# Two blocks of ScalarE's work moved across the step boundary: the second half's query blocks and the first convolution taps

## The chip, the cores and the metric

The kernel runs on one core of one Trainium2 chip. The metric is the device time of one execution in microseconds (us); lower is better. Each engine of the core runs its own instruction stream in the order in which it is written, and streams wait for each other by semaphores. TensorE does the matmuls, VectorE and GpSimd the elementwise work, ScalarE activations and copies, and SyncE issues most DMAs.

## The reference

An mLSTM block with a short convolution, then causal attention over the batch axis, then a mixture of experts with top 2 of 8, on x of shape 4 x 32 x 32 x 128 (4 batches of 1024 tokens, 128 channels), all in float32. Cut to what matters here:

```python
up = xs @ W_up.T
x_m, z = (up[..., :INNER], up[..., INNER:])
xp = jnp.pad(x_m, ((0, 0), (K - 1, 0), (0, 0)))
x_conv = conv_b + sum((xp[:, k:k + S, :] * conv_w[:, 0, k] for k in range(K)))
x_act = jax.nn.silu(x_conv)
q = jnp.einsum('bsnd,nod->bsno', xa, Wq).reshape(B, S, INNER)   # k alike, v from x_m
...
Cmat = jnp.einsum('bhid,bhjd->bhij', qh, kh) * D                # D: decay, causal
h_cell = jnp.einsum('bhij,bhjd->bhid', Cmat / (norm + EPS), vh)
...
h = hn + skip * x_act
h = h * jax.nn.silu(z)
out = h @ W_down.T
...
Q = jnp.tanh(jnp.einsum('tnd,ed->tne', H, fc_w) + fc_b)         # attention
e = jnp.einsum('tne,e->tn', Q, score_w)
```

INNER is 256 (8 heads of 32), the convolution has K = 4 taps, and the attention's T axis is the 4 batches.

## The kernel before, in words

The 1024 tokens are cut into T = 8 chunks of 128, and each chunk holds all 4 batches. The first part of the kernel (to about 400 us) is a loop of 8 steps, written out in full for each engine by a function `step(t)`. Step t does the mLSTM of chunk t: the eight products n = 0 to 7 (two halves f of the heads by four batches b), each an exponential, a score product, a multiplication and a product with the values. Between them stand pieces of other chunks: k, v, gates and queries of chunk t+1 (`qkv`, `gate_inputs`, `q_copy`), the up product and the convolution of chunks t+2 and t+3, the attention of chunks t-2 and t-3, the routing of chunks t-3 and t-4. After the loop comes a drain, then the experts in rounds, then the sum and the store. The order on each engine is written out by hand.

The pieces that matter here, by the names in the code and in the rows:

- `head(t, n)` on TensorE writes the exponents of product n into pA[n % 2] (L923, L924, L926) and the scores into pS[n % 2] (L931). `exps(t, n)` on ScalarE writes D from pA (L586). `weigh(t, n)` on VectorE writes PT = pS x D (L1365). `values(t, n)` on TensorE adds the product of PT and vext into pO (L950). `head(t, n)` waits until exps(t, n-2) has run.
- The scores of a half f need its queries spread into blocks: `q_diagonal(t, f)` on ScalarE copies qT into the diagonal blocks of qbd2[t % 2] by four copies of 32 rows (L561; in the rows w, since the buffer shares its memory with w1 and w2). The four products of the second half (n = 4 to 7) wait for q_diagonal(t, 1).
- `first_tap(t, f)` on ScalarE starts the convolution of chunk t (L491, into cacc); `conv` on VectorE adds the other three taps (L1306), and `silu_x(t)` on ScalarE makes xact (L506). A first tap waits for the silu of the chunk before, since they share cacc.
- `up(t, 2, ...)` on TensorE writes z into the two PSUM banks of pG (L862), and `silu_z(t)` on ScalarE reads them into sz (L512). All products outside pA, pS and pO take the two banks of pG in turn, in an order fixed by a list (class `Ring`); who takes a bank waits until its last reader is done. The next to take the bank of the first z half, from step 2 on, is the attention product `attn_fc(t-2)` (L975). Behind it stand the logits (L996), head(t+1, 1), the product with the state, and `attn_score` (L982), which needs ScalarE's tanh (`attn_tanh`, L628, into qat).
- On VectorE, `softmax_in` (from L1444) reads the scores of attention, then come `attn_bias` (L1438), the norms of the second half, weigh(t, 1), and the new state (`new_state`, L1374). The first of the products for k of chunk t+1 (L872) takes a bank that the new state has read. ScalarE's `attn_rows` (L603) waits for attn_bias.
- `out_copy(t, f)` (L593) copies pO, `square` (L598) squares it for the norm. The product with the state of the next half waits for that copy.
- ScalarE changes its function table twice a step (L734 for silu and tanh, L746 for exp and ln).

Of the kernel before, what the change touches and what calls it, by code (L numbers as in the profile page):

```python
# [31 lines left out]
T = S // P  # L32
# [3 lines left out]
HALVES = INNER // P  # L36
# [71 lines left out]
def block_kernel(nc, a, out):  # L108
    ctx = ExitStack()
    with ctx:  # L110
# [8 lines left out]
        def sem(name):  # L119
            if name not in sems:  # L120
                sems[name] = ctx.enter_context(nc.semaphore(name))
            return sems[name]
# [223 lines left out]
        def arrived(eng, t, name):  # L346

            bank, n = use(t, name)
            eng.wait_ge(sem(f"general{bank}_written"), n + 1)
            return pG[bank], sem(f"general{bank}_read")  # L350

        def taken(eng, t, name):

            bank, n = use(t, name)
            eng.wait_ge(sem(f"general{bank}_read"), n + 1)
# [6 lines left out]
        def after(eng, name, count):  # L362

            if count > 0:
                eng.wait_ge(sem(name), count)
# [93 lines left out]
        def _(act):  # L459
# [26 lines left out]
            def first_tap(t, f):  # L486

                taken(act, t, f"xm{f}")
                act.wait_ge(sem("halo_moved"), 2 * t + f + 1)
                after(act, "xact_ready", 2 * t)  # L490
                nc.scalar.activation(cacc[:, f], xm2[t % 2][:, f, :, 0:P], ACT.Identity, bias=vecs[:, 0, f:f + 1],  # L491
                                     scale=convw[:, f, 0:1]).then_inc(sem("tap0_done"), 1)

            def xm_copy(t, f):
                bank, read = arrived(act, t, f"xm{f}")
                if t > 1:
                    act.wait_ge(sem("halo_moved"), 2 * (t - 1) + f + 1)
                nc.scalar.activation(xm2[t % 2][:, f, :, CONV - 1:], bank[:, :].rearrange("p (b i) -> p b i", b=B),
                                     ACT.Copy).then_inc(read, 1)

            def silu_x(t):
                after(act, "scores_ready", NH * (t - 1))
                after(act, "sx_ready", t - 1)
                for f in range(HALVES):
                    act.wait_ge(sem("conv_done"), 2 * t + f + 1)
                    nc.scalar.activation(xact2[t % 2][:, f], cacc[:, f], ACT.Silu).then_inc(sem("xact_ready"), 1)  # L506
# [48 lines left out]
            def q_diagonal(t, f):  # L555
                if t == 1 and f == 0:
                    act.wait_ge(sem("blank_made"), 1)
                taken(act, t, f"q{f}")
                for h in range(HPH):
                    rows = slice(DH * h, DH * h + DH)  # L560
                    nc.scalar.activation(qbd2[t % 2][rows, f, :, h, :], qT[rows, f], ACT.Copy).then_inc(  # L561
                        sem("diagonal_made" if h == HPH - 1 else "copied_part"), 1)
# [12 lines left out]
            def gtok_copy(t):  # L575
                bank, read = arrived(act, t, "gtok")
                after(act, "norm_taken", 2 * (t - 1))
                nc.scalar.activation(gtok2[t % 2][:, 0].rearrange("p b h -> p (b h)"), bank[:, 0:BH],
                                     ACT.Copy).then_inc(sem("gscale_ready"), 1)
                nc.scalar.activation(gtok2[t % 2][:, 1].rearrange("p b h -> p (b h)"), bank[:, BH:2 * BH],  # L580
                                     ACT.Copy).then_inc(read, 1)

            def exps(t, h):
                act.wait_ge(sem("exponents_ready"), NH * t + h + 1)
                after(act, "weighted", NH * t + h - 1)
                nc.scalar.activation(D[:, h % 2].rearrange("p b i -> p (b i)"), pA[h % 2][:, :], ACT.Exp  # L586
                                     ).then_inc(sem("decay_ready"), 1)
# [8 lines left out]
            def square(t, f):  # L596
                act.wait_ge(sem("half_copied"), 4 * t + 2 * f + 2)
                nc.scalar.activation(dsq[:, f], osb[:, f, :, :, 0:DH], ACT.Square).then_inc(sem("dsq_done"), 1)  # L598

            def attn_rows(s):  # L600
                act.wait_ge(sem("bias1_made"), s + 1)
                for b in range(B):
                    nc.scalar.activation(hnm2[s % 2][:, b, :], x12[s % 2][:, b, :], ACT.Identity, bias=nb1[:, b:b + 1],  # L603
                                         scale=rs1[:, b:b + 1]).then_inc(sem("h1_ready"), 1)
# [16 lines left out]
            def attn_turned(s):  # L621
                bank, read = arrived(act, s, "hnT")
                nc.scalar.activation(hnmT[:, :, :].rearrange("p b i -> p (b i)"), bank[:, :], ACT.Copy
                                     ).then_inc(read, 1)
# [6 lines left out]
            def attn_exp(s):  # L631
                act.wait_ge(sem("wat_ready"), s + 1)
                nc.scalar.activation(wat[:, :, :], wat[:, :, :], ACT.Exp).then_inc(sem("wat_exp"), 1)
# [6 lines left out]
            def route_exp(s):  # L640
                act.wait_ge(sem("pex_ready"), s + 1)
                nc.scalar.activation(pex[:, :, :], pex[:, :, :], ACT.Exp).then_inc(sem("pex_exp"), 1)
# [21 lines left out]
            gate_exps(0)  # L664
            exps(0, 0)
            gtok_copy(0)
            for f in range(HALVES):
                xm_copy(2, f)

            def step(t):  # L670
                now, nxt = t < T, t + 1 < T
                one, two, three, four = 0 <= t - 1 < T, 0 <= t - 2 < T, 0 <= t - 3 < T, 0 <= t - 4 < T
                if now:
                    exps(t, 1)
                if 0 < t and t + 2 < T:
                    for f in range(HALVES):
                        first_tap(t + 2, f)
                if two:
                    attn_rows(t - 2)
                if three:  # L680
                    attn_exp(t - 3)
                if now:
                    exps(t, 2)
                if two:
                    attn_turned(t - 2)
                if now:
                    q_diagonal(t, 1)
                if t == 0:
                    silu_x(1)
                    nc.scalar.preload_act_table_set("natural_log_exp_and_others")  # L690
                    for f in range(HALVES):
                        first_tap(2, f)
                if now:
                    exps(t, 3)
                if nxt:
                    qkv(t + 1, 0)
                if four:
                    route_exp(t - 4)
                if now:
                    exps(t, 4)  # L700
                if nxt:
                    qkv(t + 1, 1)
                    qkv(t + 1, 2)
                if four:
                    send_rows(t - 4)
                if now:
                    out_copy(t, 0)
                    square(t, 0)
                if nxt:
                    qkv(t + 1, 3)  # L710
                if now:
                    exps(t, 5)
                if nxt:
                    gate_inputs(t + 1)
                    q_copy(t + 1)
                    q_diagonal(t + 1, 0)
                if now:
                    exps(t, 6)
                if t + 3 < T:
                    xm_copy(t + 3, 0)  # L720
                if three:
                    route_rows(t - 3)
                if now:
                    exps(t, 7)
                if nxt:
                    gate_exps(t + 1)
                if three:
                    rows_turned(t - 3)
                if t + 3 < T:
                    xm_copy(t + 3, 1)  # L730
                if nxt:
                    exps(t + 1, 0)
                if now:
                    nc.scalar.preload_act_table_set("silu_and_others")  # L734
                if nxt:
                    gtok_copy(t + 1)
                if now:
                    out_copy(t, 1)
                    square(t, 1)
                    silu_z(t)  # L740
                if t + 2 < T:
                    silu_x(t + 2)
                if two:
                    attn_tanh(t - 2)
                if now or two:
                    nc.scalar.preload_act_table_set("natural_log_exp_and_others")  # L746

            for t in range(T):
                step(t)
# [1285 lines left out]
```

## Time and profile before

| | |
|---|---|
| median of 3 runs | 641.89 us (638.5 to 642.31) |
| the profiled execution | 641.89 us, its span 640.1 us |
| ScalarE busy | 366.2 us, 57% of the span |
| TensorE busy (matmuls) | 525.4 us, 82% |
| VectorE busy | 460.4 us, 72% |
| granted TensorE clock, mean | 0.904 |

The span is what the trace covers; the time of the profiled execution is a little longer. Rows of the trace give a start and a duration in us; what stands in brackets at the end of a row is the time for which the engine was idle before it, and the instruction on another engine that ended this wait. PE is TensorE, PEld its weight load, ACT ScalarE, DVE VectorE, POOL GpSimd. The table above gives shares of the whole span, while steps, drain and experts have different limits; the ends of two steps lie some 35 to 47 us apart.

### The profile page before, as it was taken

The page shows a single profiled execution, that of the slowest core. Times are in us where ns is not written, and L with a number is a line of the kernel's source. Part 1 is how long each engine was busy: PE and PEld are TensorE (multiplying, and loading weights), DVE is VectorE, ACT ScalarE, POOL GpSimd, SP SyncE. Part 2 cuts the span into 40 slices and gives each one's busy share as a digit, 9 for nine tenths or more (in the row PEclk, how much of TensorE's full clock was granted, in tenths as well). Part 3 has the DMA queues.
Part 4 walks back from the last instruction along what each step waited for, and adds up shares of the span by engine and source line. Part 5 has one row for each costly group of instructions (what it writes and reads, how often), then busy time and mean ns, then how long its engine had stood idle before and what let it go on. Part 6 is the DMA issues. An engine that isn't in the chain of part 4 may idle for free.

```text
span 640.1 us, 12706 instructions
## 1 busy us (share of the span) xinstructions
PE 525.4 (82%) x3372; PEld 407.0 (64%) x3373; DVE 460.4 (72%) x1466; ACT 366.2 (57%) x924; POOL 281.3 (44%) x289
## 2 busy tenths in 40 slices
PE   4568999999999989989889998543578999999940
PEld 3444757657666667566566666432368999999940
DVE  8625667776777879979968696878665677776726
ACT  5166767676585785776666855434244555555620
POOL 7711025232251253654544627556663444445430
PEclk9569999999999999999899979555599999999985
DMA  6000000000000000000000503201132222222219
GB/s 166 33 2 0 1 0 1 2 1 0 1 2 1 1 1 14 21 1 19 17 1 18 149 1 104 76 19 34 47 103 67 61 63 68 64 62 60 74 53 347
DMA packets 34574, 28.08 MB, mean 44 GB/s; under 512 B 6823, under 2 KB 30265, under 8 KB 34528
## 3 DMA queue, kind: packets, MB, share of 16 engines
q1 hardware_dynamic: 24288, 16.45, 9.2%
q0 software_dynamic: 4352, 8.47, 3.7%
q10 hardware_dynamic: 5888, 2.62, 1.4%
q8 instruction: 21, 0.34, 0.2%
q14 instruction: 25, 0.20, 0.1%
HBM read 16.36 MB, written 11.67 MB: 44 GB/s over the span
## 4 chain that ended last, share of the span: by engine, by line
PE 44%; DVE 22%; issue 9%; ACT 9%; DMA 7%; SPq 4%; POOL 4%; DVEq 1%; POOLq 0%; ACTq 0%
PE pO L1191 6%; PE pO L950 4%; PE pS L931 4%; PE pS L1178 3%; DVE x_tok L1470 3%; PE pA L1178 3%; ACT w L561 3%; PE pG L862 2%; PE pG L892 2%; PE pO L940 2%; DVE cacc L1306 2%; DVE PT L1365 2%; DMA ktok<-expert_out 2%; PE pG L872 2%; DMA expert_out<-yT,vext 1%
## 5 line engine op out<-in xcount | busy, mean ns | idle before, releaser
L950 PEld LDWEIGHTS pO<-vext,PT 128*128 128x128 f32 x512 | 64.3, 193 | 23.5 <-DVE PT L1365 16.0
L950 PE MATMUL pO<-vext,PT 128*128 128x33 f32 x512 | 65.2, 272 | 6.3 <-DVE PT L1365 6.3
L931 PE MATMUL pS<-w,xact 128*128 128x512 f32 x128 | 67.4, 609 | 0.0
L785 ACT ACTIVATE sz<-pA,b1f 128x128 f32<-128x128 f32 x144 | 41.2, 369 | 43.5 <-PE pA L1178 43.5
L1933 POOL TENSOR_TENSOR rs<-rs,mhalf 128x4 f32<-128x4 f32 x16 | 16.4, 1024 | 104.2 <-DVE rs L1483 55.2
L1933 POOL TENSOR_TENSOR var<-var,mhalf 128x16 f32<-128x16 f32 x16 | 49.2, 3075 | 29.1 <-DVE var L1397 29.1
L1941 POOL DMA_INDIRECT expert_rows<-xrow,slot x48 | 49.1, 1024 | 25.0 <-issue 11.5
L785 ACT ACTIVATE sx<-pS,b1f 128x128 f32<-128x128 f32 x144 | 41.2, 368 | 31.1 <-PE pS L1178 31.1
L586 ACT ACTIVATE D<-pA 128x512 f32<-128x512 f32 x64 | 38.1, 595 | 34.3 <-PE pA L926 33.8
L2000 POOL DMA_INDIRECT expert_out<-yT,vext x36 | 35.4, 982 | 49.2 <-DVE yT L1784 48.9
L1365 DVE TENSOR_TENSOR PT<-pS,D 128x512 f32<-128x512 f32 x64 | 44.0, 687 | 9.3 <-ACT D L586 7.1
L2000 POOL DMA_INDIRECT expert_out<-yT,vs x36 | 35.8, 995 | 27.5 <-DVE yT L1784 19.5
L1764 DVE TENSOR_SCALAR osb<-pG,lngbT 128x128 f32<-128x128 f32 x72 | 29.5, 410 | 25.2 <-PE pG L1168 19.7
L1306 DVE SCALAR_TENSOR_TENSOR cacc<-xm,convw,cacc 128x512 f32<-128x512 f32 x48 | 39.4, 820 | 6.4 <-ACT cacc L491 5.1
L561 ACT ACTIVATE w<-qT 32x512 f32<-32x512 f32 x64 | 39.9, 624 | 1.2
L1927 POOL TENSOR_TENSOR KVm<-KV,headmask 128x1056 f32<-128x1056 f32 x7 | 16.9, 2415 | 53.3 <-PE pO L940 53.3
L1191 PE MATMUL pO<-w,sz 128*128 x288 | 38.1, 275 | 0.1
L1191 PE MATMUL pO<-w,sx 128*128 x288 | 38.1, 275 | 0.0
L862 PE MATMUL pG<-xT,wupT 128*128 128x512 f32 x64 | 36.9, 696 | 0.5 <-issue 0.5
L1780 DVE TENSOR_TENSOR qpT<-pO,b2b 128x128 f32<-128x128 f32 x72 | 20.8, 289 | 22.5 <-PE pO L1191 21.8
L1191 PEld LDWEIGHTS pO<-w,sz 128*128 128x128 f32 x288 | 35.0, 192 | 0.3 <-issue 0.3
L1191 PEld LDWEIGHTS pO<-w,sx 128*128 128x128 f32 x288 | 35.0, 192 | 0.2 <-issue 0.2
(345 smaller groups left out, 1391.9 us busy)
## 6 DMA issues: line engine op xcount, KB each, us to landing
vs<-expert_rows SPq DMA_DIRECT2D x36, 65.0 KB, 1.9
vext<-expert_rows SPq DMA_DIRECT2D x36, 65.0 KB, 1.8
x_tok<-in_x SPq DMA_DIRECT2D x8, 256.0 KB, 5.7
w<-in_L_ffn_W SPq DMA_DIRECT2D x8, 256.0 KB, 4.8
w<-in_L_ffn_W SPq DMA_DIRECT2D x1, 2048.0 KB, 10.5
xT<-expert_out SPq DMA_DIRECT2D x4, 512.0 KB, 5.1
out<-x_tok ACTq DMA_DIRECT2D x8, 256.0 KB, 6.6
expert_rows<-xrow,slot POOLq DMA_INDIRECT x48, 2.4
```

Source lines behind the costliest of these rows:

```text
L561: nc.scalar.activation(qbd2[t % 2][rows, f, :, h, :], qT[rows, f], ACT.Copy).then_inc(sem("diagonal_made" if h == HPH - 1 else "copied_par ...
L785: nc.scalar.activation(hidT[u % 2][:, k, :], bank[:, ROWS * (k % 2):ROWS * (k % 2 + 1)], ACT.Gelu, bias=b1f[:, u % WBUFS, k:k + 1]).then_i ...
L862: mm(bank[:, :], wupT[:, lo + f, :], xT[:, :, P * t:P * t + P], start=True, stop=True).then_inc(written, 1)
L931: mm(pS[n % 2][:, :], xact2[t % 2][:, f, b, :], qbd2[t % 2][:, f, b].rearrange("p h i -> p (h i)"), start=True, stop=True).then_inc(sem("s ...
L950: last = mm(pO[b // 2][:, o:o + DE], PT[:, n % 2, h, :], vext2[t % 2][:, b, HPH * f + h, :], start=False, stop=True, skip_group_check=True)
L1178: last = mm(bank[:, ROWS * (k % 2):ROWS * (k % 2 + 1)], w1f[u % WBUFS][:, P * k:P * k + P], xeT[:, u % WBUFS, :], start=True, stop=True)
L1191: last = mm(o, hidT[u % 2][:, k, P * j:P * j + P], w2[:, bass.ds(e, 1), k, :].rearrange("p e c -> p (e c)"), start=(k == 0), stop=(k == FK ...
L1306: v.scalar_tensor_tensor(cacc[:, f], xm2[t % 2][:, f, :, k:k + P], convw[:, f, k:k + 1], cacc[:, f], ALU.mult, ALU.add).then_inc(sem("tap_ ...
L1365: v.tensor_tensor(PT[:, h % 2].rearrange("p b i -> p (b i)"), pS[h % 2][:, :], D[:, h % 2].rearrange("p b i -> p (b i)"), ALU.mult).then_i ...
L1933: g.tensor_tensor(ap, ap, mhalf[:, 0:n], ALU.pow).then_inc(sem(done), 1)
L1941: g.indirect_dma_start(xs, bass.IndirectOffsetOnAxis(slots[side(s)][:, k, b:b + 1].bitcast(U32), 0), xrows[side(s)][:, b, k, :], None).the ...
L2000: g.indirect_dma_start(y2, bass.IndirectOffsetOnAxis(xin[u // 4][:, u % 4, j, C + 1:C + 2].bitcast(U32), 0), yout[:, u % OUTS, j, :], None ...
```

## The change

Both moves are in ScalarE's order alone.

- q_diagonal(t, 1) stood in the middle of step t, between attn_turned(t-2) and exps(t, 3). It now stands at the end of step t-1, right behind gtok_copy(t) and ahead of out_copy(t-1, 1), and for chunk 0 ahead of the loop, before the two xm copies.
- first_tap(t+2, f) stood at the start of step t, right behind exps(t, 1). It now stands at the very end of step t-1, behind the table load for exp. Only the taps of chunks 3 to 7 move.

```diff
@@ ahead of the loop
             gate_exps(0)
             exps(0, 0)
             gtok_copy(0)
+            q_diagonal(0, 1)
             for f in range(HALVES):
                 xm_copy(2, f)
@@ in step(t)
                 if now:
                     exps(t, 1)
-                if 0 < t and t + 2 < T:
-                    for f in range(HALVES):
-                        first_tap(t + 2, f)
                 if two:
                     attn_rows(t - 2)
@@
                 if two:
                     attn_turned(t - 2)
-                if now:
-                    q_diagonal(t, 1)
                 if t == 0:
                     silu_x(1)
@@
                 if nxt:
                     gtok_copy(t + 1)
+                    q_diagonal(t + 1, 1)
                 if now:
                     out_copy(t, 1)
                     square(t, 1)
@@
                 if now or two:
                     nc.scalar.preload_act_table_set("natural_log_exp_and_others")
+                if t + 3 < T:
+                    for f in range(HALVES):
+                        first_tap(t + 3, f)
```

ScalarE at the end of step 3, from the gtok copies to the first exponential of step 4 behind the table load, before the change (w2 is the query-block buffer, osb the copy of pO, qat the tanh):

```order
L580 ACTIVATE gtok0<-pG0 128x32
L593 ACTIVATE osb<-pO0 128x264
L593 ACTIVATE osb<-pO1 128x264
L598 ACTIVATE dsq<-osb 128x512
L512 ACTIVATE sz<-pG1 128x512
L512 ACTIVATE sz<-pG0 128x512
L506 ACTIVATE xact1<-cacc 128x512 x2
L628 ACTIVATE qat<-pG1,fcb 128x512
L746 ACT_TABLE_LOAD
L586 ACTIVATE D<-pA1 128x512
L491 ACTIVATE cacc<-xm0,vecs,convw 128x512 x2
```

And with the change, the same place on ScalarE:

```order
L580 ACTIVATE gtok0<-pG0 128x32
L561 ACTIVATE w2<-qT 32x4x128 x4
L593 ACTIVATE osb<-pO0 128x264
L593 ACTIVATE osb<-pO1 128x264
L598 ACTIVATE dsq<-osb 128x512
L512 ACTIVATE sz<-pG1 128x512
L512 ACTIVATE sz<-pG0 128x512
L506 ACTIVATE xact1<-cacc 128x512 x2
L628 ACTIVATE qat<-pG1,fcb 128x512
L743 ACT_TABLE_LOAD
L491 ACTIVATE cacc<-xm0,vecs,convw 128x512 x2
L586 ACTIVATE D<-pA1 128x512
```

The four block copies came in ahead of the copy of pO, and the two first taps now stand ahead of the exponential.

ScalarE in the middle of step 4, before the change:

```order
L603 ACTIVATE hnm0<-x10,nb1,rs1 128x128 x4
L633 ACTIVATE wat<-wat 128x16
L586 ACTIVATE D<-pA0 128x512
L623 ACTIVATE hnmT<-pG0 128x512
L561 ACTIVATE w2<-qT 32x4x128 x4
```

With the change, from the same instruction on:

```order
L603 ACTIVATE hnm0<-x10,nb1,rs1 128x128 x4
L633 ACTIVATE wat<-wat 128x16
L586 ACTIVATE D<-pA0 128x512
L623 ACTIVATE hnmT<-pG0 128x512
L586 ACTIVATE D<-pA1 128x512
```

The four block copies are gone from there, and the next exponential follows at once.

TensorE at the end of step 3, the same before and with the change:

```order
L862 MATMUL pG1<-xT,wupT 128x512
L862 MATMUL pG0<-xT,wupT 128x512
L975 MATMUL pG1<-hnmT,fcwT 128x512
L996 MATMUL pG0<-wr,xtT 128x8 x4
L923 MATMUL pA1<-pick,g30 128x512
L924 MATMUL pA1<-cexp0,negunit 128x512
L926 MATMUL pA1<-maskneg,ident_b 128x512
L931 MATMUL pS1<-w2,xact0 128x512
L940 MATMUL pO0<-KVm,qpT 128x132 x2
L940 MATMUL pO1<-KVm,qpT 128x132 x2
L982 MATMUL pG1<-scw,qat 128x1 x4
```

Nothing moved here; the attention product L975 takes the bank pG1 that ScalarE's first sz instruction reads.

## Rows read from the trace of the kernel before

**Rows 1.** The page, part 1: busy time of each engine (share of the span) and instructions.

```profile
PE 525.4 (82%) x3372; PEld 407.0 (64%) x3373; DVE 460.4 (72%) x1466; ACT 366.2 (57%) x924; POOL 281.3 (44%) x289
```

**Rows 2.** ScalarE by line, shapes apart: count, busy us, mean ns, idle before.

```profile
L561 ACT ACTIVATE w<-qT 32x512 f32<-32x512 f32 x64 | 39.9, 624 | 1.2
```

**Rows 3.** The chain that ended last, 200 to 260 us: start, us, what.

```profile
222.59 1.28 ACT L734
```

**Rows 4.** ScalarE in order of time, step 3 into step 4: start, us, instruction [idle].

```profile
224.06 0.68 ACT L593 ACTIVATE osb<-pO 128x264 f32<-128x264 f32 x2
225.31 1.09 ACT L512 ACTIVATE sz<-pG 128x512 f32<-128x512 f32 x2
227.33 0.68 ACT L628 ACTIVATE qat<-pG,fcb 128x512 f32<-128x512 f32 x1
229.32 0.60 ACT L586 ACTIVATE D<-pA 128x512 f32<-128x512 f32 x1
229.82 1.51 ACT L491 ACTIVATE cacc<-xm,vecs,convw 128x512 f32<-128x512 f32 x2
231.98 1.65 ACT L603 ACTIVATE hnm<-x,nb,rs 128x128 f32<-128x128 f32 x4 [0.66 <-DVE nb L1438]
236.81 2.57 ACT L561 ACTIVATE w<-qT 32x512 f32<-32x512 f32 x4
```

**Rows 5.** TensorE in order of time, the same stretch.

```profile
223.78 1.98 PE L862 MATMUL pG<-xT,wupT 128*128 128x512 f32 x4
225.94 1.12 PE L975 MATMUL pG<-hnmT,fcwT 128*128 128x512 f32 x2 [0.18 <-ACT sz L512]
230.12 0.95 PE L982 MATMUL pG<-scw,qat 128*128 128x1 f32 x8
240.22 0.48 PE L872 MATMUL pG<-kg,xact 128*128 128x144 f32 x2 [1.53 <-DVE KV L1374]
```

**Rows 6.** VectorE in order of time, steps 3 and 4.

```profile
184.54 1.05 DVE L1446 TENSOR_TENSOR_SCAN emax<-esc 128x4 f32<-128x4 f32 x1
...
231.10 0.16 DVE L1444 COPY esc<-pG 128x4 f32<-128x4 f32 x1 [3.02 <-PE pG L982]
231.30 0.17 DVE L1446 TENSOR_TENSOR_SCAN emax<-esc 128x4 f32<-128x4 f32 x1
234.00 0.68 DVE L1365 TENSOR_TENSOR PT<-pS,D 128x512 f32<-128x512 f32 x1
```

**Rows 7.** Waits of TensorE, 60 to 400 us: in total, times, longest.

```profile
PEld pG L975 <- ACT sz L512: 6.5, 6, 2.0
...
PE pG L872 <- DVE KV L1374: 5.6, 6, 1.5
```

**Rows 8.** TensorE in step 0, in order of time.

```profile
72.30 0.51 PE L872 MATMUL pG<-kg,xact 128*128 128x144 f32 x2 [0.64 <-ACT xact L506]
```

**Rows 9.** ScalarE in steps 1 and 2, in order of time.

```profile
102.56 0.60 ACT L586 ACTIVATE D<-pA 128x512 f32<-128x512 f32 x1
...
141.86 0.60 ACT L586 ACTIVATE D<-pA 128x512 f32<-128x512 f32 x1
```

**Rows 10.** VectorE in steps 1 and 2, in order of time.

```profile
104.47 0.68 DVE L1365 TENSOR_TENSOR PT<-pS,D 128x512 f32<-128x512 f32 x1
...
145.02 0.68 DVE L1365 TENSOR_TENSOR PT<-pS,D 128x512 f32<-128x512 f32 x1
```

**Rows 11.** ScalarE at the end of step 5.

```profile
318.27 0.60 ACT L512 ACTIVATE sz<-pG 128x512 f32<-128x512 f32 x1 [0.52 <-PE pG L862]
```

**Rows 12.** TensorE at the end of step 5.

```profile
319.68 1.08 PE L975 MATMUL pG<-hnmT,fcwT 128*128 128x512 f32 x2
```

**Rows 13.** TensorE in step 3, in order of time.

```profile
188.87 1.08 PE L950 MATMUL pO<-vext,PT 128*128 128x33 f32 x8 [1.23 <-DVE PT L1365]
```

**Rows 14.** Two stretches: us, TensorE busy (instructions), granted clock, DMA share, GB/s.

```profile
190.00:193.00 3.00, 3.00 (x9) 0.51 0.00 0
240.00:243.00 3.00, 2.77 (x32) 1.00 0.01 3
```

## The prediction

> **What bounds the kernel now.** I read the page first. No engine is full over the whole span [rows 1], and ScalarE, the only engine whose order changes, is among the less busy ones. That average says nothing about a wait, so I went to the eight steps of the first part (about 60 to 400 us), where all the moved instructions lie, and there to the order in time of three engines across the end of step 3 and the first half of step 4. TensorE runs the two z products until 225.76 and starts the attention product at 225.94, after a wait of 0.18 us for sz, that is for ScalarE [rows 5]. On ScalarE the table load, the two gtok copies, the copy of pO, its square and sz then follow one another without a gap, and sz begins at 225.31 [rows 4]; the chain that ended last runs through this stretch of ScalarE, from its table load at 222.59 [rows 3]. Behind the attention product comes the tanh, and then the score product, for which VectorE sits idle 3.02 us until 231.10 [rows 5, 6]. From there VectorE works without a pause through the new state, and TensorE waits 1.53 us for that at 240.22 [rows 5]. So within a step the bound goes ScalarE (table load to sz), TensorE (attention product to score), VectorE (softmax to new state), TensorE. ScalarE is critical at the end of a step, and slack in the middle: it waits 0.66 us for VectorE before the hnm rows at 231.98, and its four query-block copies from 236.81 end at 239.38, before TensorE can begin the next k product at 240.22 [rows 4, 5].
>
> **The change part by part.** Two things move on ScalarE. None is added or dropped: the 64 block copies of 624 ns stay 64 [rows 2], and the first taps 16. Nothing on another engine moves, no DMA is issued by what moves, and the table loads are as many as before.
>
> First, the four copies that make the second half's query blocks of step t+1 (2.57 us in a row, [rows 4]) go from the middle of step t+1 to the end of step t, ahead of the copy of pO, the square, sz, the silu of x and the tanh. Second, the two first taps (1.51 us, [rows 4]) go from behind the second exponential of a step to ahead of it. What waits behind the block copies: TensorE for sz's bank (the attention product writes into it), VectorE for the copy of pO and the square, TensorE's product with the state (for pO to be copied), then ScalarE's own tanh, table load and the second exponential of the next step. That one comes 2.57 + 1.51 = 4.08 us later than now.
>
> End of step 3. sz now begins at 225.31 and would begin at 227.88. Its first half is done some 0.6 us later, so the attention product starts at about 228.5 in place of 225.94: 2.6 us of new idle time on TensorE, with nothing ahead of it to fill that, since TensorE's order is fixed. The product with the state has slack: pO's copy ends at 224.74 and would end at 227.31, while that product comes after attention, logits and a head, so behind 229. The tanh keeps its place behind the attention product (it starts at 227.33 now and would at 229.9). The score is 2.6 us later, so VectorE's 3.02 us wait becomes about 5.6. The second exponential ends at 229.92 and would end at 234.00; the multiplication that wants it stands on VectorE at 234.00 now and moves to 236.6 with the score [rows 4, 6]: the 4.08 us have cover there, and the taps cost nothing. Were the score not late, that cover would be just used up. The middle of step 4 gives nothing back, since the 2.57 us that leave ScalarE there were ahead of a wait for TensorE, which waits for VectorE. Step 4 costs 2.6 us.
>
> The same pattern stands at the ends of steps 2, 3, 4 and 6; the weight load of the attention product waited for sz 6 times, up to 2.0 us [rows 7]. That is 2.6 us each, except at the end of step 2: there VectorE's scan at 184.54 took 1.05 us against 0.17 us in step 4, beside a GpSimd multiplication [rows 6], and TensorE waits 1.23 us for VectorE soon after [rows 13]. Being later than that GpSimd work takes 0.9 us off: 1.7 us. At the end of step 5 TensorE is late: sz begins at 318.27 after 0.52 us idle [rows 11], so it could have begun at 317.75 and now would at 320.32; its first half ends at 320.9 and the attention product, at 319.68 now, moves by 1.2 us [rows 12].
>
> Ends of steps 0 and 1. There is no attention product yet, and the state product has just enough room (0.1 us late). What counts is the second exponential, 4.08 us later: in step 1 it ends at 103.16 and would end at 107.24, and VectorE's multiplication at 104.47 moves by 2.8 us; in step 2 it ends at 142.46 and would at 146.54, against 145.02: 1.5 us [rows 9, 10]. TensorE's next values product stands directly behind each of them.
>
> Step 0 gains. The block copies of step 0 go ahead of the copies of xm, where ScalarE waits anyway, and the silu of step 1 comes 2.57 us earlier; the 0.64 us that TensorE waits for it go [rows 8]. More is not to be had there: 0.6 us.
>
> Sum: -0.6 + 2.8 + 1.5 + 1.7 + 2.6 + 2.6 + 1.2 + 2.6 = 14.4 us. Nothing is given back after step 7, whose own order at its end is unchanged.
>
> **The clock.** This is the term that no row settles. After a wait of 1.23 us at 188.87 [rows 13] the granted clock was 0.51 from 190 to 193 us, the lower of its two levels (1.2 GHz), with TensorE busy all the 3 us [rows 14]: about 1.5 us lost. After a wait of 1.53 us at 240.22 [rows 5] it did not fall: 1.00 from 240 to 243 us [rows 14]. Five of the new waits are of 2.6 to 2.8 us (in step 1 and at the ends of steps 2, 3, 4 and 6); that of step 2 takes the place of the wait in step 3 that has its fall already, so four new falls at most, 4 x 1.5 = 6 us, and at least none. They are longer than either wait in these rows, and the two rows point in opposite ways, so I take half, 3 us. A rule speaks for the upper end: the Trainium skill, "TensorE: Matmul & The Clock Gate", section "HAM oscillation — how this bites in real kernels", says that waits between bursts of matmuls can drop the array to its low clock again and again, so that each burst starts slow; by it the sum would be 14.4 + 6 = 20.4 us. By the wait at 240.22 alone it would be 14.4.
>
> The profiled run took 641.89 us with a span of 640.1, so 1.8 us lie outside the span; it is also the median of the three times. 641.9 + 14.4 + 3 = 659.3, so **659 us**.
>
> **The rivals.** (a) The clock falls at every new wait, and for longer than in rows 14: 14.4 + 6 = 20.4, or 26 if a fall costs twice as much; 662 to 668 us. For it: the new waits are longer than the one that was followed by a fall. Against: 1.53 us without one. (b) Absorbed: VectorE gets ahead while TensorE waits, and TensorE's later waits in the same step (1.53 us and smaller ones, about 2.3 us in all in step 4, as an estimate) shrink, so that a step costs 0.3 us and only steps 1 and 2 cost: 641.9 - 0.6 + 2.8 + 1.5 + 5 x 0.3 = 647 us. Against it: VectorE's work up to the new state stands behind the score, which is late too. (c) Faster: ScalarE in the middle of the step is the real holder of the k product, and the wait for the new state that the profile names is a wait for ScalarE's copies. Then up to the 5.6 us of those six waits [rows 7] go, with 0.6 in step 0, if at the same time the attention product's bank came free early enough, which decides: 641.9 - 6.2 = 635.7 us. Against: sz follows the block copies in one queue. That the change does not do what it says is excluded by the order of the instructions.
>
> **How the numbers follow.** Forecast (the wait at the attention product, with none to two or three falls of the clock, 654 to 662 us): 0.62. (a) 0.18. (b) 0.10, of which half within 1%. (c) 0.04. A partial cover of another kind, 0.06, half of it within 1%. A change of 1% is about what a measurement of this kernel tells from none. Slower by over 1% (above 648.3): 0.88, within 1% 0.09, faster 0.03. The range reaches from the absorbed case to long falls of the clock: 648 to 668.
>
> **What would show it.** In the changed profile TensorE's wait for sz before the attention product should read 2 to 3 us at the ends of steps 2, 3, 4 and 6 and about 1 us at step 5; VectorE's waits for the score 5 to 6 us in place of 3.02; ScalarE's idle time before hnm and before the k copies larger. In step 1 the multiplication should wait over 2 us for the second exponential. The wait of 0.64 us in step 0 should be gone. The forecast is wrong if TensorE's idle time does not grow by some 14 us between 60 and 400 us, or if it grows in the middle of the steps.

## The result, and the profile after

| | before | with the change |
|---|---|---|
| median | 642.1 us (638.5 to 642.89, 4 runs) | 671.13 us (666.02 to 673.18, 4 runs) |
| ratio | | 1.0452, 95% interval 1.0379 to 1.0525 |
| profiled execution | 641.89 us, span 640.1 | 671.59 us, span 669.8 |
| granted TensorE clock, mean | 0.904 | 0.883 |

The change makes the kernel 29 us slower. Slower was forecast, by 17 us, with a range that ended at 668: the measured time lies outside it.

The page of the changed kernel first; it answers to [rows 1]:

```profile
PE 543.4 (81%) x3372; PEld 418.4 (62%) x3373; DVE 457.8 (68%) x1466; ACT 366.5 (55%) x924; POOL 282.5 (42%) x289
```

TensorE's matmuls are busy 18 us more for the same instructions: some of them ran at the low clock. No other engine has more to do.

ScalarE of the changed kernel, end of step 3 and start of step 4, answering to [rows 4] (start, us, instruction, idle time before it and who ended it):

```profile
231.66 2.57 ACT L561 ACTIVATE w<-qT 32x512 f32<-32x512 f32 x4
234.25 0.67 ACT L593 ACTIVATE osb<-pO 128x264 f32<-128x264 f32 x2
...
237.73 0.69 ACT L628 ACTIVATE qat<-pG,fcb 128x512 f32<-128x512 f32 x1
238.44 1.28 ACT L743 ACT_TABLE_LOAD   x1
239.73 1.52 ACT L491 ACTIVATE cacc<-xm,vecs,convw 128x512 f32<-128x512 f32 x2
241.16 0.57 ACT L586 ACTIVATE D<-pA 128x512 f32<-128x512 f32 x1
245.50 1.65 ACT L603 ACTIVATE hnm<-x,nb,rs 128x128 f32<-128x128 f32 x4 [3.77 <-DVE nb L1438]
...
250.50 0.60 ACT L586 ACTIVATE D<-pA 128x512 f32<-128x512 f32 x1
```

The four block copies stand ahead of the copy of pO, the square and sz. The second exponential (241.16) is behind the taps. The hnm rows wait 3.77 us in place of 0.66, and the exponential at 250.50 follows at once where the block copies had been: the slack in the middle of the step has grown by what was taken out of it.

TensorE in the same stretch, answering to [rows 5]:

```profile
231.38 1.98 PE L862 MATMUL pG<-xT,wupT 128*128 128x512 f32 x4
236.13 1.57 PE L975 MATMUL pG<-hnmT,fcwT 128*128 128x512 f32 x2 [2.76 <-ACT sz L512]
237.49 1.71 PE L996 MATMUL pG<-wr,xtT 128*128 128x8 f32 x8
...
240.28 1.91 PE L931 MATMUL pS<-w,xact 128*128 128x512 f32 x2
241.99 1.81 PE L940 MATMUL pO<-KVm,qpT 128*128 128x132 f32 x8
243.63 0.95 PE L982 MATMUL pG<-scw,qat 128*128 128x1 f32 x8
...
253.74 0.48 PE L872 MATMUL pG<-kg,xact 128*128 128x144 f32 x2 [1.53 <-DVE KV L1374]
```

The wait ahead of the attention product is 2.76 us where it was 0.18. Then the attention product, the logits, the scores and the product with the state each take 1.6 to 1.9 us, against 1.12, 0.95, 1.02 and 1.06 us at full clock (the score product at 243.63 is back at 0.95). From the first z product to the score product it is 243.63 - 231.38 = 12.25 us, and it was 6.34: 5.9 us more, of which 2.6 are the wait. The wait for the new state at 253.74 is 1.53 us as before, so nothing is given back.

VectorE there, answering to [rows 6]:

```profile
244.62 0.16 DVE L1444 COPY esc<-pG 128x4 f32<-128x4 f32 x1 [5.19 <-PE pG L982]
244.82 0.17 DVE L1446 TENSOR_TENSOR_SCAN emax<-esc 128x4 f32<-128x4 f32 x1
...
247.52 0.68 DVE L1365 TENSOR_TENSOR PT<-pS,D 128x512 f32<-128x512 f32 x1
```

It waits 5.19 us for the score product, after 4.89 us for the logits just before. The multiplication that wants the second exponential runs at 247.52, over 5 us after it was ready: the taps' 1.5 us had cover.

TensorE's waits from 60 to 425 us, answering to [rows 7] (total, times, longest):

```profile
PE pG L975 <- ACT sz L512: 12.3, 5, 2.8
PE pO L950 <- DVE PT L1365: 10.1, 10, 2.3
PE pG L872 <- DVE KV L1374: 6.0, 7, 1.5
```

VectorE in step 1, answering to [rows 10], waits for the exponential that is 4.1 us late:

```profile
107.34 0.69 DVE L1365 TENSOR_TENSOR PT<-pS,D 128x512 f32<-128x512 f32 x1 [2.45 <-ACT D L586]
```

Last the granted clock, answering to [rows 14], in five stretches: behind the four new waits of 2.7 us, at the ends of steps 2, 3, 4 and 6, and behind a wait of 2.04 us for VectorE in step 7 (us, TensorE busy, clock):

```profile
188.00:193.00 5.00, 4.52 (x11) 0.66 0.01 2
236.00:244.00 8.00, 7.87 (x28) 0.57 0.01 2
286.00:295.00 9.00, 6.55 (x18) 0.62 0.01 2
387.00:394.00 7.00, 7.00 (x21) 0.52 0.01 3
414.00:421.00 7.00, 7.00 (x28) 0.51 0.13 43
```

In each the clock goes to 0.5, the lower of the two levels (1.2 GHz): in the first for 3.4 us, in the others for some 7 us. Where the mean is above 0.52 the stretch holds some time at full clock as well.

A table over all eight steps shows where the time went. An interval runs from the first z product (L862 x4) of one step's end to that of the next, in the two traces; "low clock" is how long in it the granted clock was at the lower level, added up from stretches of 1 us.

| interval ends at step | before, us | low clock | after, us | low clock | more | forecast without clock | left over |
|---|---|---|---|---|---|---|---|
| 0 | 36.77 | 0.0 | 36.88 | 1.6 | +0.1 | -0.6 | 0.7 |
| 1 | 39.30 | 0.0 | 41.90 | 0.0 | +2.6 | +2.8 | -0.2 |
| 2 | 41.02 | 0.0 | 44.06 | 3.4 | +3.0 | +1.5 | 1.5 |
| 3 | 45.87 | 3.4 | 47.56 | 3.4 | +1.7 | +1.7 | 0.0 |
| 4 | 46.51 | 0.0 | 52.42 | 6.8 | +5.9 | +2.6 | 3.3 |
| 5 | 45.92 | 0.0 | 51.29 | 6.8 | +5.4 | +2.6 | 2.8 |
| 6 | 45.17 | 3.4 | 46.89 | 6.8 | +1.7 | +1.2 | 0.5 |
| 7 | 33.67 | 6.8 | 42.64 | 17.1 | +9.0 | +2.6 | 6.4 |
| sum | 334.23 | 13.6 | 363.64 | 45.9 | +29.4 | +14.4 | 15.0 |

The wait at the end of step t falls into interval t+1. Where the low clock did not grow (intervals 1 and 3) the forecast of the waits holds to 0.2 us. What is left over, 15.0 us, goes with 32.3 us more at low clock, in which at most half of each is lost, 16 us. In interval 6 both kernels have a fall of 3.4 us at the end of step 5, which matters for the filled kernel below. After the last step nothing changes: 29.4 of the 29.7 us between the two spans have come about by then.

The same eight intervals as one stretch, before and then changed (us, TensorE busy, clock):

```profile
60.82:395.05 334.23, 309.94 (x1838) 0.98 0.05 13
60.98:424.62 363.64, 324.78 (x1836) 0.94 0.04 13
```

TensorE's idle time in them grew from 24.3 to 38.9 us, by 14.6. The prediction called itself wrong if that growth were not some 14 us, so this sign came true. TensorE's busy time grew by 14.8 us for the same products, and that is the part for which the forecast had 3 us.

### The profile page after: what moved, and what is told of

Same layout as the page of the kernel before. It is cut to its first block, busy times and chain, and to the rows that moved or that the text cites. A ratio compares the mean times of both kernels' runs of the same rounds, so it can differ in the third digit from the quotient of the medians.

```text
span 669.8 us, 12706 instructions
## 1 busy us (share of the span) xinstructions
PE 543.4 (81%) x3372; PEld 418.4 (62%) x3373; DVE 457.8 (68%) x1466; ACT 366.5 (55%) x924; POOL 282.5 (42%) x289
## 4 chain that ended last, share of the span: by engine, by line
PE 44%; DVE 22%; ACT 11%; issue 9%; DMA 7%; SPq 4%; DVEq 1%; POOL 1%; POOLq 0%; ACTq 0%
PE pS L931 5%; PE pO L1191 5%; PE pO L950 5%; ACT w L561 4%; PE pS L1178 3%; DVE x_tok L1470 3%; PE pA L1178 2%; DVE cacc L1306 2%; PE pO L940 2%; PE pG L892 2%; DVE PT L1365 2%; PE pG L975 2%; DMA expert_out<-yT,vext 2%; PE pG L862 2%; DMA ktok<-expert_out 2%
## 5 line engine op out<-in xcount | busy, mean ns | idle before, releaser
L931 PE MATMUL pS<-w,xact 128*128 128x512 f32 x128 | 72.3, 649 | 0.0
L1365 DVE TENSOR_TENSOR PT<-pS,D 128x512 f32<-128x512 f32 x64 | 44.0, 688 | 14.8 <-ACT D L586 9.1
L862 PE MATMUL pG<-xT,wupT 128*128 128x512 f32 x64 | 36.8, 693 | 0.5 <-issue 0.5
```

Source lines behind the costliest of these rows:

```text
L862: mm(bank[:, :], wupT[:, lo + f, :], xT[:, :, P * t:P * t + P], start=True, stop=True).then_inc(written, 1)
L931: mm(pS[n % 2][:, :], xact2[t % 2][:, f, b, :], qbd2[t % 2][:, f, b].rearrange("p h i -> p (h i)"), start=True, stop=True).then_inc(sem("s ...
L1365: v.tensor_tensor(PT[:, h % 2].rearrange("p b i -> p (b i)"), pS[h % 2][:, :], D[:, h % 2].rearrange("p b i -> p (b i)"), ALU.mult).then_i ...
```

## The experiments

Each kernel was timed against the kernel before on its own chip; ratios are to that one, with a 95% interval. The theory: TensorE's new waits make 14 us, as forecast, and the rest is the clock that falls behind them. The rival: the rest is the second exponential, 4.1 us late in every step, and the low clock only goes with it.

**The two moves apart.** Query blocks moved, taps as before:

```diff
@@ of the changed kernel, step(t)
                     exps(t, 1)
+                if 0 < t and t + 2 < T:
+                    for f in range(HALVES):
+                        first_tap(t + 2, f)
@@
-                if t + 3 < T:
-                    for f in range(HALVES):
-                        first_tap(t + 3, f)
```

> Only the query blocks of the second half move to the end of the step; the first taps stay behind the second exponential. Theory (waits of TensorE for sz, each followed by a fall of its clock, make the loss; the taps matter only in steps 1 and 2): the second exponential is 1.5 us less late, which counts in steps 1 and 2 alone, so 3 to 5 us below the changed kernel, 666 to 668 us. Rival (the surplus over the forecast is the second exponential, 4.1 us late in every step): 1.5 us less in each of five steps, 663 us or lower.

667.58 us, ratio 1.0403 (1.0348 to 1.0457). In step 1 VectorE's multiplication waits 1.04 us in place of 2.45:

```profile
103.85 0.69 DVE L1365 TENSOR_TENSOR PT<-pS,D 128x512 f32<-128x512 f32 x1 [1.04 <-ACT D L586]
```

The interval is 40.52 us in place of 41.90. The medians are within each other's intervals, so the taps' share in the changed kernel is small and not told from none by the time; the trace has it at 1.4 us in interval 1. The rival's 663 us is outside the runs (665.25 to 669.82).

Taps moved, query blocks as before (the same edit from the other side, on the kernel before):

```diff
@@ of the kernel before, step(t)
-                if 0 < t and t + 2 < T:
-                    for f in range(HALVES):
-                        first_tap(t + 2, f)
@@ behind the table load at the end
+                if t + 3 < T:
+                    for f in range(HALVES):
+                        first_tap(t + 3, f)
```

> Only the first taps move to the end of the step; the query blocks stay in the middle. Theory: the second exponential is 1.5 us late and has cover for it in all steps but step 1 (0.2 us), so 642 us, within 1 us of the kernel before. Rival (a late second exponential costs in every step): 7 us more, 649 us.

643.81 us, ratio 1.0018 (0.9990 to 1.0047): no difference. The attention product waits as little as before (there is no bracket on its row):

```profile
271.60 1.98 PE L862 MATMUL pG<-xT,wupT 128*128 128x512 f32 x4
273.67 1.12 PE L975 MATMUL pG<-hnmT,fcwT 128*128 128x512 f32 x2
```

So the taps alone cost nothing. The loss comes with the query blocks, and the taps add to it in step 1 only.

**The clock.** The changed kernel with products that nobody reads in TensorE's wait:

```diff
@@ of the changed kernel, TensorE, step(t)
                 if two:
+                    warm(pS[1], (0, 0, 3, 3, 3, 1, 3, 0)[t] if now else 0)
                     attn_fc(t - 2)
```

`warm(bank, n)` writes n products of 512 columns into a bank, here one whose last reader is done.

> The changed kernel with products that nobody reads (3 each at the ends of steps 2, 3, 4 and 6, 1 at step 5; 0.9 us each at full clock) in TensorE's wait for sz. The results are the same. Theory (the falls of the clock behind these waits cost some 3 us each): the waits stay filled, the falls go, 10 to 14 us below the changed kernel, 657 to 661 us. Rival (the surplus is elsewhere, the clock is a by-product): 671 us or more, since nothing starts earlier.

658.66 us, ratio 1.0264 (1.0209 to 1.0320): 12.5 us below the changed kernel with more work on TensorE and no instruction allowed to start earlier. End of step 3, TensorE (L914 is the filling; 6 rows are 3 products), and the clock in the stretches behind three such places:

```profile
232.31 2.74 PE L914 MATMUL pS<-xT,wupT 128*128 128x512 f32 x6
235.23 1.12 PE L975 MATMUL pG<-hnmT,fcwT 128*128 128x512 f32 x2 [0.18 <-ACT sz L512]
```

```profile
235.00:243.00 8.00, 7.82 (x49) 1.00 0.01 2
284.00:292.00 8.00, 7.90 (x46) 1.00 0.01 2
379.00:387.00 8.00, 7.82 (x46) 1.00 0.02 6
```

The attention product still begins 4.7 us behind the first z product, as in the changed kernel (235.23 - 230.49 and 236.13 - 231.38), so the delay is all there; the clock is 1.00 and the score product comes at once. Over the eight intervals this kernel has 10.2 us at low clock in place of 45.9, and takes 16.0 us more than the kernel before, against 14.4 forecast for the waits. Intervals 5 and 7 have no low clock and are 2.5 and 2.6 us longer than before, as forecast. Interval 6 has none either and is 1.2 us longer, which agrees with the forecast by luck. In the kernel before, the z products of step 5 ran at the low clock and took 3.67 us in place of 1.98:

```profile
316.21 3.67 PE L862 MATMUL pG<-xT,wupT 128*128 128x512 f32 x4
```

Without that fall interval 6 of the kernel before is 43.82 us (in the kernel with three fills, below), and against that the delay is 2.5 us. The forecast of 1.2 us at the end of step 5 held only as long as TensorE was late there by a fall of its clock. The ratio's interval (1.0209 to 1.0320) lies wholly below the changed kernel's (1.0379 to 1.0525). This shows both parts: the clock is worth about 12 us, the delay 14 to 16.

**The same place, busy in place of idle.** The kernel before with the same line:

```diff
@@ of the kernel before, TensorE, step(t)
                 if two:
+                    warm(pS[1], (0, 0, 3, 3, 3, 1, 3, 0)[t] if now else 0)
                     attn_fc(t - 2)
```

> The kernel before with the same unread products (3 at the ends of steps 2, 3, 4 and 6, 1 at step 5) ahead of the attention product; ScalarE's order is that of before. TensorE reaches the attention product 2.7 us later without ever being idle. Theory (a delay there goes one for one into the time, and the rest of the loss is the clock): 1.7 + 3 x 2.7 + 0.8 = 10.6 us more than the kernel before, 653 to 655 us. Rival (VectorE and TensorE catch up later in the step, so that a delay alone costs little): 643 to 647 us. No more stretches of low clock than in the kernel before.

651.02 us, ratio 1.0113 (1.0087 to 1.0139), 2 us below what was expected. End of step 3:

```profile
225.92 2.74 PE L914 MATMUL pS<-xT,wupT 128*128 128x512 f32 x6
228.49 1.02 PE L975 MATMUL pG<-hnmT,fcwT 128*128 128x512 f32 x2
```

The attention product begins 4.4 us behind the first z product, not 4.7, and 2.2 before: the products end a little before ScalarE would have let it start in the changed kernel. Intervals 4 and 5 are 2.1 us longer each with no low clock, for a delay of 2.2 to 2.3 us. So a delay of TensorE at this point goes almost one for one into the time, also when unread products make it; the rival that VectorE or TensorE catches up (643 to 647 us) is out. That no more low clock would come did not hold in the profiled execution, the slowest of this kernel (653.7 us): it has 15.5 us against 13.6, and 10.2 of them make interval 7 40.52 us long.

**The blocks behind sz.** The changed kernel with the query blocks behind the tanh, so that the copy of pO, the square, sz, the silu and the tanh no longer wait for them:

```diff
@@ of the changed kernel, ScalarE, step(t)
                     gtok_copy(t + 1)
-                    q_diagonal(t + 1, 1)
@@
                     attn_tanh(t - 2)
+                if nxt:
+                    q_diagonal(t + 1, 1)
```

> The changed kernel with the query blocks behind the tanh in place of ahead of the copy of pO: the second exponential is as late as in the changed kernel (4.1 us), but sz is not. Theory: no wait at the attention product and no fall behind it; steps 1 and 2 still lose 2.8 and 1.5 us and perhaps one fall, 646 to 650 us. Rival (the late second exponential makes the loss): close to the changed kernel, 665 to 671 us.

649.74 us, ratio 1.0107 (1.0075 to 1.0139). The second exponential is as late as in the changed kernel, sz is not:

```profile
229.38 1.99 PE L863 MATMUL pG<-xT,wupT 128*128 128x512 f32 x4
231.54 1.12 PE L976 MATMUL pG<-hnmT,fcwT 128*128 128x512 f32 x2 [0.18 <-ACT sz L512]
```

Intervals 4 to 7 are 46.50, 45.91, 45.10 and 33.65 us, those of the kernel before within 0.1; intervals 1 and 2 are the changed kernel's (41.90 and 44.04). So the late exponential costs 5.6 us in steps 1 and 2, of which 1.5 go with a fall of the clock in step 2, and nothing from step 4 on. All the rest of the loss comes from the blocks standing ahead of this run of instructions. Which one of the run matters the edit does not tell; the trace names sz as what TensorE waits for (2.76 us in the changed kernel, 0.18 here), and the kernel before with products in the same place shows what a delay there costs.

**Half the wait.** Two of the four copies at the step's end, two in the middle:

```diff
@@ of the changed kernel, ScalarE
-            def q_diagonal(t, f):
+            def q_diagonal(t, f, heads=range(HPH)):
@@ middle of step(t)
+                if 0 < t < T:
+                    q_diagonal(t, 1, (2, 3))
@@ end of step(t)
-                    q_diagonal(t + 1, 1)
+                    q_diagonal(t + 1, 1, (0, 1))
```

> The changed kernel with only two of the four query-block copies at the end of a step, the other two in the middle as before (all four ahead of the loop for chunk 0). The wait for sz is 1.3 us in place of 2.7. Delay alone: -0.6 + 1.5 + 0.2 + 0.4 + 3 x 1.3 + 0.3 = about 6 us, 649 us. Theory with a fall of the clock behind each such wait too: 6 + 4 x 2 to 3, 657 to 661 us. If only the longer waits bring falls: 649 to 652 us. Half of the changed kernel's loss would be 657 us.

649.36 us, ratio 1.0094 (1.0068 to 1.0120). Half of the copies moved cost 5.9 us against the kernel before, a fifth of the changed kernel's loss:

```profile
223.81 1.98 PE L864 MATMUL pG<-xT,wupT 128*128 128x512 f32 x4
227.26 1.13 PE L977 MATMUL pG<-hnmT,fcwT 128*128 128x512 f32 x2 [1.46 <-ACT sz L512]
```

The wait is 1.4 to 1.5 us at four places, and the low clock follows directly behind one of them, the one shown, for 3.4 us (from 229 us). Interval 7 has 6.8 us of it, but that begins at 379 us, behind a later wait for VectorE (1.24 us, ended at 378.10), where the kernel before has a fall too. So the theory of a fall behind each of the four (657 to 661 us) is out, and the time is that of the delay alone (649 us).

**A third of the filling.** One product in each wait in place of three:

```diff
-                    warm(pS[1], (0, 0, 3, 3, 3, 1, 3, 0)[t] if now else 0)
+                    warm(pS[1], (0, 0, 1, 1, 1, 0, 1, 0)[t] if now else 0)
```

> The changed kernel with one unread product in each of the four waits of 2.7 us, none at step 5, so that 1.8 us of idle time are left in each. Theory: the delay stays 14 us, and of the 12 us that the full fill took off, part comes back, as waits of 1.2 to 1.8 us are followed by a fall in some places and not in others: 659 to 666 us. If only waits above 2 us bring falls: as the full fill, 658 to 660 us. If any wait does: as the changed kernel, 668 to 671 us.

665.41 us, ratio 1.0343 (1.0306 to 1.0380). It leaves waits of 1.8 to 1.9 us:

```profile
230.97 1.02 PE L914 MATMUL pS<-xT,wupT 128*128 128x512 f32 x2
233.89 1.12 PE L975 MATMUL pG<-hnmT,fcwT 128*128 128x512 f32 x2 [1.91 <-ACT sz L512]
```

It has 41.0 us at low clock from step 0 to step 7, nearly the changed kernel's 45.9, and nearly 7 of the 12 us that the full filling took off are back. The low clock follows directly behind two of its four waits of 1.8 to 1.9 us (from 235 and 386 us, 3.4 us each). The other 34 us stand behind waits that the filling did not touch: 6.8 of them in step 1, behind a wait of 2.26 us that the changed kernel went through at full clock. So a third of the filling keeps less than half of its gain, but the trace does not tie the rest to the length of the waits that are left.

**Turned to use: the kernel before.** It has waits too that a fall of the clock follows. One product in each of three of them:

```diff
@@ of the kernel before, TensorE, step(t), ahead of values(t, 1)
+                if t in (3, 7):
+                    pe.wait_ge(sem("decay_ready"), NH * t + 2)
+                    warm(pA[1], 1)
@@ ahead of values(t, 7)
+                if t == 5:
+                    pe.wait_ge(sem("decay_ready"), NH * t + 8)
+                    warm(pA[1], 1)
```

> The kernel before with one unread product (0.9 us) in three waits of TensorE that stood ahead of a fall of its clock there (values product 1 of steps 3 and 7, values product 7 of step 5). Theory (the idle time brings the falls): up to three falls go, 1.5 to 3 us each at most, so 637 to 642 us. Rival (the falls come with anything else, or others come in their place): 643 us, or a little more where a product outlasts the wait.

639.86 us, ratio 0.9941 (0.9920 to 0.9962): faster than before by 0.6%. In step 3 the product shortens the wait of [rows 13] from 1.23 to 0.37 us, and the clock behind it does not fall:

```profile
187.48 1.02 PE L914 MATMUL pA<-xT,wupT 128*128 128x512 f32 x2
188.87 1.08 PE L950 MATMUL pO<-vext,PT 128*128 128x33 f32 x8 [0.37 <-DVE PT L1371]
```

```profile
188.00:194.00 6.00, 5.28 (x34) 1.00 0.00 0
```

Interval 3 is 44.17 us in place of 45.87, which prices that fall at 1.7 us. The fall at the end of step 5 is gone too: interval 6 is 43.82 us in place of 45.17. In step 7 it moved: the clock is low for 6.8 us behind a later wait (2.04 us, ended at 383.05), and interval 7 is 36.73 us against 33.67. That took the gain of the other two away again, so the eight intervals of the profiled execution sum to 334.19 us, as before; the 0.6% stands in the medians.

> The same with the query blocks of chunk 0 alone moved ahead of the loop, as the changed kernel has them (the later chunks stay in the middle of their steps). Theory: 0.6 to 0.7 us below the kernel without that move, 636 to 642 us. Rival: no difference.

The edit on top of it: `q_diagonal(0, 1)` ahead of the loop as in the change, and `if 0 < t < T` ahead of the one in the middle of the step. 638.37 us, ratio 0.9917 (0.9894 to 0.9940), the fastest kernel measured, 5 us below the kernel before. Its interval overlaps with that of the kernel without this move, so the timing does not tell the two apart. Traces without low clock in interval 0 do show the move: 36.08 or 36.09 us (in the three kernels with query blocks alone, the full filling and the halves) against 36.77 before, 0.7 us.

A further product ahead of the first k product of steps 4 to 6:

```diff
@@ on top of the fastest, TensorE, step(t), behind state(t, 3)
+                    if t in (4, 5, 6):
+                        pe.wait_ge(sem("decay_ready"), NH * t + 3)
+                        warm(pA[0], 1)
```

> The fastest kernel so far (three fills and the blocks of chunk 0 ahead of the loop) with one more unread product ahead of the first k product of steps 4, 5 and 6, where TensorE waits 1.5 us for the new state. In the trace of before no fall of the clock follows these waits. Theory: nothing to gain there, 638 us, within 1 us of the kernel without them. Rival (the falls that remain are prepared there): 635 to 637 us.

640.69 us, ratio 0.9936 (0.9905 to 0.9966): nothing gained, as the theory had it, though 2 us above the expected time; that difference is inside the intervals and in the trace goes with a fall in interval 7 (10.2 us at low clock) that the other run's trace has not. The products fill waits of 1.5 us behind which no fall had come.

## Why the prediction was wrong

*The bound.* Right. Slack in the middle of the step, none at its end: putting the query blocks behind the tanh brought intervals 4 to 7 back to those of before.

*The wait for sz.* Right, place and size: 2.67, 2.76, 2.67, 1.40 and 2.76 us measured, against 2.6 at four places and 1.2 at step 5. The 1.2 us hang on a fall of the clock at the end of step 5, which both profiled executions happen to have. The filled kernel has none there, and its wait is 2.7 us (0.9 filled and 1.81 left).

*Steps 1 and 2.* In step 1 2.6 us against 2.8. In step 2 the 1.5 us are there, with 1.5 more for a fall of the clock; the kernel with a third of the filling has no low clock in interval 2, and 42.38 us against 41.02.

*The taps.* Right: no cost from step 3 on; alone they cost nothing measurable.

*Step 0.* The 0.6 us are real (0.7 in traces without low clock) but the changed kernel's profiled run lost 0.8 to a low clock there, from before the wait that was taken away.

*The absorbed part at the end of step 2.* Right, 1.7 us, and for the reason given. The scan took 0.17 us in the changed kernel (at 194.72) where it had taken 1.05, which takes 0.9 off 2.6. Interval 3 had a fall of the clock before and has one after, as the prediction said. With the wait filled and no fall, the interval was 45.87 us against 44.17 of the kernel before with its fall taken away: the same 1.7 us, with the clock out of it.

*The clock.* This is the step that failed: "I take half, 3 us", with 6 us as its upper end. It measured 15.0 us in the traces, and 12.5 us came back in the time when the waits were filled. Two things were wrong in it. First the number: the prediction had four new falls at most, of which two would come. In the changed kernel one came behind each of the four waits at the attention product, the one at step 2 in place of an old one, and none behind the fifth long wait that the prediction counted, in step 1 (2.26 us). But more came where it had expected none: in step 2 (behind 1.35 us), step 6 (behind 1.53) and step 7 (behind 2.04, besides one behind 1.25 as before). Waits of 1.53 us at this place had been passed at full clock in the kernel before, at 240.22 for one. Second the price: 1.5 us came from one fall of 3 us length. Behind the waits of 2.7 us the low clock lasted 6.8 us at steps 4 and 5, over attention product, logits, scores and product with the state, all of which VectorE was idle for; the falls cost 3.3 and 2.8 us there, and 6.4 in step 7, where three came. The trace of before had a longer one (6.8 us, in step 7), but it was not among the rows that set the price, and there it cost nothing: the same interval is 33.64 us without any low clock. The rule of the Trainium skill cited in the prediction, page "TensorE: Matmul & The Clock Gate", section "HAM oscillation — how this bites in real kernels", that waits between bursts can bring the low clock back each time, is what the trace then showed: the clock went back to the low level behind every one of the new waits of 2.7 us (0.52 to 0.66 in the first four stretches above), though not behind the 2.26 us in step 1.

*The rivals.* The case of falls at every wait and twice the price, given a part of 0.18 and ending at 668 us, was the nearest, and short of it by 3 us. Its mechanism, falls behind the new waits that last longer than the one in [rows 14], is nearest to what came about; the falls behind other waits came on top. Absorbed and faster are out: the wait for the new state stayed at 1.53 us and its total at 6.0.

## What to carry to other kernels

A piece of work moved out of an engine's slack to another place costs by what stands behind it in that queue: look for who takes over the buffer of the next few instructions, on TensorE above all. When a wait is put on TensorE's path, its price is its length and then a stretch at half clock behind it, over whatever stands there; price that stretch by the longest one in the trace, and put the case "behind every wait" into the range. Where a wait can't be removed, products that nobody reads can hold the clock up, here 12 us in the changed kernel and 0.6% in the kernel before. And where one interval of a trace agrees with the forecast, look at the clock in both traces before calling the term right: at step 5 here a fall in the kernel before hid half of the delay.

## What the runs showed of the hardware

The same low clock had very different prices. Behind the waits at the ends of steps 3 and 4 of the changed kernel a stretch of 6.8 us cost 3.3 and 2.8 us; VectorE was busy 0.19 of the 8 us from 236 to 244, waiting for the products that ran in them. In interval 7 of the kernel before 6.8 us of low clock were free: 33.67 us, and 33.64 with none. There VectorE was busy 7.79 of the 8 us from 374 to 382, and TensorE's next wait for it was 0.61 us, where it is 2.04 in the traces at full clock. In the same interval of the kernel with three fills the 6.8 us came later, from 384 us, with VectorE busy 2.99 of 8 us, and cost 3.1 us.

Waits of 1.4 to 1.5 us at the attention product were followed by the low clock at some places and not at others: of the four in the kernel with halves, one was; of the four of 1.8 to 1.9 us in the kernel with a third of the filling, two. The four of 2.7 us in the changed kernel all were. But length alone does not decide: in step 1 of the kernel with the blocks behind the tanh, TensorE waits 2.59 us and the clock stays up,

```profile
107.79 1.08 PE L951 MATMUL pO<-vext,PT 128*128 128x33 f32 x8 [2.59 <-DVE PT L1366]
```

and a wait of 2.26 us at the same place was followed by low clock in the filled kernels and not in the changed one.

What stays open is why a particular wait of 1.2 to 2.6 us is followed by a fall and the next is not. The falls in interval 7 differ between runs of nearly the same kernel (0, 6.8 and 10.2 us in the three versions of the filled kernel before, whose profiled executions took 640.0, 640.6 and 641.5 us).
